# Loads, transposes and products at the beginning of a fused cross-attention and soft-MoE kernel, put in another order

**Profiler page.** One profiled execution on the slowest core, in us unless ns is written; L12 is line 12 of the kernel. 1 busy time (PEld: TensorE's weight loads), 2 busy tenths in 40 slices (PEclk: granted clock), 3 DMA queues, 4 the chain that ended last, 5 costly groups with the idle time before them and its releaser, 6 DMA issues.

```text
span 448.8 us, 7525 instructions
## 1 busy us (share of the span) xinstructions
PE 429.8 (96%) x3038; PEld 392.6 (87%) x3038; DVE 339.1 (76%) x620; ACT 247.1 (55%) x422; POOL 137.5 (31%) x75
## 2 busy tenths in 40 slices
PE   1899999999999999999999999999999999899997
PEld 1788899999999999889999998989999888898986
DVE  2367776887587768757898778988997999668871
ACT  1375556665665356554665566646755654633641
POOL 1408100503050005030624043264440343446740
PEclk9999999999999999999999999999999999999999
DMA  7162110111001001110020011000100000576000
GB/s 224 52 143 34 65 25 12 13 68 19 13 13 70 19 12 14 68 19 13 9 73 19 12 13 69 19 1 15 14 18 2 12 13 23 90 193 183 1 3 20
DMA packets 15110, 19.05 MB, mean 42 GB/s; under 512 B 3954, under 2 KB 10882, under 8 KB 15076
## 3 DMA queue, kind: packets, MB, share of 16 engines
q1 hardware_dynamic: 13604, 16.48, 14.8%
q10 hardware_dynamic: 1472, 2.10, 1.6%
HBM read 18.32 MB, written 0.26 MB: 41 GB/s over the span
## 4 chain that ended last, share of the span: by engine, by line
PE 77%; DVE 10%; ACT 5%; DMA 3%; issue 2%; POOL 2%; POOLq 1%; SPq 0%
PE turned L617 15%; PE scores L605 8%; PE acc L639 8%; PE acc L637 8%; PE acc L638 8%; PE scores L607 8%; PE scores L606 8%; PE misc L654 3%; PE misc L549 3%; DMA ctx_raw<-in_ctx_dram 3%; DVE small L1221 2%; PE misc L679 2%; DVE pT_l L1231 2%; PE misc L543 2%; ACT prob L995 2%
## 5 line engine op out<-in xcount | busy, mean ns | idle before, releaser
L988 ACT CAST pT_h<-turned 125x512 fp32r<-125x512 f32 x168 | 94.9, 589 | 122.4 <-PE turned L617 121.7
L1231 DVE TENSOR_TENSOR pT_l<-turned,pT_h 125x512 fp32r<-125x512 f32 x168 | 112.2, 686 | 59.5 <-ACT pT_h L988 58.8
L1221 DVE TENSOR_REDUCE small<-scores 128x1 f32<-128x500 f32 x168 | 109.2, 674 | 10.2 <-PE scores L607 10.1
L617 PE MATMUL turned<-ident,prob 128*125 128x128 f32 x672 | 94.7, 276 | 2.8 <-DVE pT_l L1231 2.6
L617 PEld LDWEIGHTS turned<-ident,prob 128*125 128x125 f32 x672 | 87.5, 187 | 10.5 <-DVE pT_l L1231 4.3
L637 PE MATMUL acc<-pT_h,ctx_nh 125*128 125x256 f32 (+1 forms) x288 | 94.6, 329 | 0.0
L995 ACT ACTIVATE prob<-scores,small 128x1500 f32<-128x1500 f32 x56 | 84.9, 1516 | 14.5 <-DVE small L1224 14.5
L639 PE MATMUL acc<-pT_h,ctx_nl 125*128 125x256 f32 (+1 forms) x288 | 86.5, 300 | 0.0
L638 PE MATMUL acc<-pT_l,ctx_nh 125*128 125x256 f32 (+1 forms) x288 | 86.3, 300 | 0.0
L605 PE MATMUL scores<-ctx_th,qk_h 128*128 128x500 f32 x168 | 68.2, 406 | 0.7 <-DVE qk_l L1214 0.3
L607 PE MATMUL scores<-ctx_th,qk_l 128*128 128x500 f32 x168 | 65.3, 389 | 0.0
(11 more groups left out here) (166 smaller groups left out, 537.3 us busy)
## 6 DMA issues: line engine op xcount, KB each, us to landing
ctx_raw<-in_ctx_dram SPq DMA_DIRECT2D x7, 750.0 KB
rbc<-rden_row SPq DMA_DIRECT2D x15, 128.0 KB, 3.4
rbc<-rden_row SPq DMA_DIRECT2D x8, 192.0 KB, 3.0
eb<-in_L_ffn_expert_b_dram SPq DMA_DIRECT2D x4, 256.0 KB, 6.1
ctx_raw<-in_ctx_dram SPq DMA_DIRECT2D x3, 250.0 KB
wq_sb<-in_L_xattn_Wq_dram ACTq DMA_DIRECT2D x1, 512.0 KB, 4.9
wk_sb<-in_L_xattn_Wk_dram ACTq DMA_DIRECT2D x1, 512.0 KB, 8.1
wv_sb<-in_L_xattn_Wv_dram ACTq DMA_DIRECT2D x1, 512.0 KB, 9.0
```

Of the source, the lines that this page charges most:

```text
L617: last = tr(turned[0:CK, m, 128 * c:128 * c + 128], prob[u][:, CK * j:CK * j + CK], ident[:, :])
L988: nc.scalar.copy(pT_h[0:CK, PLACES[g // NT % 2][t], CPB * k:CPB * k + CPB, :], turned[0:CK, (KB * u + k) % 2, :].rearrange("p (c r) -> p c ...
L1221: m = v.tensor_reduce(bankmax[:, u, k:k + 1], scores[:, k, 0:KW], AX.X, ALU.max)
L1231: v.tensor_tensor(pT_l[0:CK, place, dst, :], turned[0:CK, (KB * u + k) % 2, :].rearrange("p (c r) -> p c r", c=CPB), pT_h[0:CK, place, dst ...
```

**Starting point.**

- time, median of 3 (lowest to highest): 452.91 us (450.67 to 454.25)
- the profiled execution: its time, its span: 450.83 us, 448.8 us
- PE busy, share of the span: 429.8 us, 96%
- DVE, ACT, POOL busy: 76%, 55%, 31%
- chain that ended last: PE, DVE, ACT, DMA: 77%, 10%, 5%, 3%
- PE busy from 0 to 5, 5 to 10, 10 to 15, 15 to 20 us: 0.00, 1.94, 2.86, 4.81 us
- DMA, 5 to 10 and 10 to 15 us: 287 and 124 GB/s

**Reference program.**

```python
def attn(x, context, Wq, Wk, Wv, Wo):            # 16 heads of 64, x (8,56,128), context (8,1500,128)
    q, k, v = x @ Wq, context @ Wk, context @ Wv  # split into heads
    sim = einsum('bihd,bjhd->bhij', q, k) * SCALE
    return (softmax(sim) @ v) @ Wo
x = x + attn(layernorm(x), ctx_1024, Wq, Wk, Wv, Wo)
x = x + soft_moe_ffn(layernorm(x))                # 64 experts, 32 slots each
```

**Patch.**

- The loads of Wv and Wo move from ACT's DMA queue to the end of SP's first loads, behind the three of the first context.
- `copy_out` of Wq's and Wk's transposes is dealt out anew between ACT and DVE; wk is turned right behind wq, before the first context chunk.
- The products of head pairs go through `head_pairs`, which alternates the two row halves; the first pair of products comes before the third context chunk.
- The third and fourth products and the second qk round (`make_qk(0, 1, 1)`) go behind the scores of tile 0.
- The inverse root of the first layernorm is taken on GpSimd (`root`, with ALU.pow) in place of ACT.Sqrt and a reciprocal.
- `keep_busy(2)` issues two products of the identity with itself, 512 columns wide, ahead of the wait for wq and again ahead of that for wk. Nothing reads them.

```diff
@@ SP
                 sp.dma_start(ctx_raw[:, chunks, :], ctx_v[0][:, chunks, :]).then_inc(ctx0_in[k], 16)
+            sp.dma_start(wv_sb[:, :], Wv).then_inc(wvo_in, 16)
+            sp.dma_start(wo_sb[:, :, :], Wo.rearrange("(j p) n -> p j n", p=128)).then_inc(wvo_in, 16)
@@ GpSimd
             gp.memset(b_raw[:, :], 0.0).then_inc(bias_zero, 1)
+            root(0, 0, NQ)
             split_ctx(0, 0, first=True)
@@ PE
+            def head_pairs(wT, right, r, k0, k1):
+                for c in range(4):
+                    j = r // 2 * 4 + c
+                    first = mm(bank(k0)[:, 128 * c:128 * c + 128], wT[0:DH, j, :], right[0:DH, j, :],
+                               start=True, stop=True)
+                    if c == 3:
+                        first.then_inc(setup_pe, 1)
+                    second = mm(bank(k1)[:, 128 * c:128 * c + 128], wT[DH:128, j, :], right[DH:128, j, :],
+                                start=True, stop=True)
+                second.then_inc(setup_pe, 1)
             pe.wait_ge(ident_ready, 1)
+            def keep_busy(n):
+                for _ in range(n):
+                    mm(bank(ACC)[:, :].rearrange("p (c r) -> p c r", c=4), ident[:, :],
+                       ident[:, :].unsqueeze(1).broadcast_to([128, 4, 128]), start=True, stop=True)
+            keep_busy(2)
             pe.wait_ge(wq_in, 16)
             turn_weight(wq_sb, 0, S0)
             turn_weight(wq_sb, 1, S1)
+            keep_busy(2)
+            pe.wait_ge(wk_in, 16)
+            turn_weight(wk_sb, 0, S2)
+            turn_weight(wk_sb, 1, T0)
             turn_ctx(0, 0, 1, first=True)
...
             turn_ctx(0, 1, 0, first=True)
-            pe.wait_ge(wk_in, 16)
-            turn_weight(wk_sb, 0, S2)
-            turn_weight(wk_sb, 1, T0)
+            pe.wait_ge(setup_act, 3)
+            head_pairs(wqT, wkT, 0, T1, S0)
             pe.wait_ge(ctxT_lo, 1)
             turn_ctx(0, 2, 1, first=True)
+            pe.wait_ge(setup_act, 4)
             pe.wait_ge(setup_dve, 3)
-            head_products(wqT, wkT, 0, T1)
-            head_products(wqT, wkT, 1, ACC)
-            pe.wait_ge(setup_act, 2)
-            head_products(wqT, wkT, 2, T0)
-            pe.wait_ge(setup_act, 3)
-            pe.wait_ge(setup_dve, 4)
             pe.wait_ge(ctxT_lo, 2)
             make_qk(0, 0, 0)
-            pe.wait_ge(ctxT_lo, 3)
-            make_qk(0, 1, 1)
@@ PE, first tiles, behind the scores of tile 0
                         if t == 0:
-                            head_products(wqT, wkT, 3, T1)
+                            make_qk(0, 1, 1)
+                            pe.wait_ge(setup_dve, 1)
+                            head_pairs(wqT, wkT, 2, T0, T1)
                             pe.wait_ge(wvo_in, 32)
                             turn_weight(wv_sb, 0, ACC)
@@ ACT
-            act.dma_start(wv_sb[:, :], Wv).then_inc(wvo_in, 16)
-            act.dma_start(wo_sb[:, :, :], Wo.rearrange("(j p) n -> p j n", p=128)).then_inc(wvo_in, 16)
-            act.wait_ge(ln_var, 1)
-            nc.scalar.activation(lnvar[:, :], lnvar[:, :], ACT.Sqrt).then_inc(ln_std, 1)
...
+            copy_out(1, wqT[:, 0:4, :], S0)
             copy_out(2, wqT[:, 4:8, :], S1)
+            copy_out(3, wkT[:, 0:4, :], S2)
             hi_ctx(0, 0, 0, 1)
             hi_ctx(0, 0, 1, 0)
-            copy_out(5, wkT[:, 4:8, :], T0)
+            copy_out(6, wqk[:, 0:8:2, :], T1, SCALE)
             hi_ctx(0, 0, 2, 1)
-            copy_out(6, wqk[:, 0:8:2, :], T1, SCALE)
             hi_qk(0, 0, 0)
             hi_qk(0, 1, 1)
             copy_out(8, wqk[:, 8:16:2, :], T0, SCALE)
@@ DVE
-                if n == 0:
-                    dve.wait_ge(ln_std, 1)
-                    v.reciprocal(lnrs[:, :], lnvar[:, :]).then_inc(ln_rs, 1)
@@ DVE, first tiles, t == 0
+                            lo_qk(0, 1, 1)
                             copy_out(9, wqk[:, 9:16:2, :], T1, SCALE)
                             lo_qk(0, 2, 0)
@@ DVE
-            copy_out(1, wqT[:, 0:4, :], S0)
+            copy_out(4, wkT[:, 4:8, :], T0)
             lo_ctx(0, 0, 0, 1)
-            dve.wait_ge(setup_pe, 3)
+            dve.wait_ge(setup_pe, 5)
             v.tensor_copy(xnT[:, :], bank(ACC)[:, 0:TOK]).then_inc(setup_dve, 1)
             lo_ctx(0, 0, 1, 0)
-            copy_out(4, wkT[:, 0:4, :], S2)
+            copy_out(7, wqk[:, 1:8:2, :], S0, SCALE)
             lo_ctx(0, 0, 2, 1)
-            copy_out(7, wqk[:, 1:8:2, :], ACC, SCALE)
             lo_qk(0, 0, 0)
-            lo_qk(0, 1, 1)
```

More of the change, by code:

```diff
@@ L210, in xattn_softmoe_kernel @@
         ln_var = sem("ln_var")
-        ln_std = sem("ln_std")
         ln_rs = sem("ln_rs")
@@ L790, in half @@
                         if t == 0:
-                            head_products(wqT, wkT, 3, T1)
+                            make_qk(0, 1, 1)
+                            pe.wait_ge(setup_dve, 1)
+                            head_pairs(wqT, wkT, 2, T0, T1)
                             pe.wait_ge(wvo_in, 32)
                             turn_weight(wv_sb, 0, ACC)
-                            pe.wait_ge(setup_act, 4)
-                            pe.wait_ge(setup_dve, 5)
+                            pe.wait_ge(setup_act, 5)
+                            pe.wait_ge(setup_dve, 4)
                             pe.wait_ge(qk_lo, 1)
@@ L798, in half @@
                         if t == 1:
-                            pe.wait_ge(setup_act, 5)
+                            pe.wait_ge(setup_act, 6)
                             turn_weight(wv_sb, 1, ACC)
@@ L803, in half @@
                         if t == 2:
-                            pe.wait_ge(setup_dve, 6)
+                            pe.wait_ge(setup_dve, 5)
                             head_products(wvT, wo_sb, 0, ACC)
@@ L810, in half @@
                         if t == 3:
-                            pe.wait_ge(setup_act, 6)
+                            pe.wait_ge(setup_act, 7)
                             head_products(wvT, wo_sb, 1, ACC)
-                            pe.wait_ge(setup_dve, 7)
+                            pe.wait_ge(setup_dve, 6)
                             turn_ctx(1, 1, 0)
@@ L817, in half @@
                         if t == 4:
-                            pe.wait_ge(setup_dve, 8)
+                            pe.wait_ge(setup_dve, 7)
                             turn_ctx(1, 2, 1)
-                            pe.wait_ge(setup_act, 7)
+                            pe.wait_ge(setup_act, 8)
                     part = share(b, t)
```

**Estimate beforehand.** The start was taken as bound by the context's arrival, then one TensorE chain. First scores 4.4 us earlier less 1.5 given back made about -3 us from 452.9, so 449.8 us, 447.4 to 452.8 in 8 of 10 cases.

**Outcome.** Faster: a run takes 1.1% less time than it did.

The changed kernel takes 447.92 us (median of 4, 447.23 to 448.66) against 453.52 us before (median of 4, 450.67 to 454.25). The medians are 5.6 us apart; the ratio on record is 0.9888, 95% interval 0.984 to 0.9937.

What follows compares the result with a forecast made beforehand.

Steps and rivals of the forecast that it cites:

- The context arrives 2 to 3 us earlier: At the start, with Wv and Wo (1 MB) queued behind the context, it was estimated to arrive 2 to 3 us earlier.
- First scores 4.4 us earlier: Tile 0: wqk ready near 15.9 us, third head product (0.8) and second qk round (1.0) off the path, scores near 18.0.
- 1.5 us given back by ScalarE's copy ahead of the exp: First tile: third product's copy stands before the first exp; scores to exp 4.7 us against 3.2, second tile loses 1.5.
- up to 1 us more: Second tile: extra gain of up to 1 us if the qk round at 26.61 us had bound it before.
- A lead gained at the start reaches the end: Behind the first tiles TensorE is 96% busy, so a lead from the start should reach the end almost whole.
- The identity products should only fill waits: TensorE at the start: the added identity products were to fill waits only; the sum has no term for them.
- the strongest case that the prediction named against a gain: Late identity products delay wk's transposes and chain 2 us; late Wv/Wo, DVE and ScalarE take the rest: 453.5 us.
- A base of 452.9 us and a sum of -3: Whole kernel: -4.4 at the first scores plus 1.5 given back, about -3 us, giving 449.8 us.
- within 1%: Whole kernel's time within 1% of before: chance 0.77, against 0.2 for faster and 0.03 for slower by over 1%.
- Sqrt, its table load and the root on GpSimd are off the path: At the start, Sqrt and its table load were held to be off the path to the first scores.

**Why the prediction was right, and what it missed.**

The main cause of the measured 5.6 us is the order of the loads: with Wv and Wo queued behind the context, and nothing else changed, the kernel took 448.74 us against 454.11 in the same comparison (medians; 3.6 us apart by the means). The 5.6 us are in two pieces. The larger, 3.66 us, is the lead from the second tile to the last between the trace of the changed kernel (448.44 us) and that of a fast execution of the kernel before (450.83 us); 2.1 us of it came with the two moved loads alone. The smaller, about 2 us between the medians, is TensorE's clock. In 23 of 40 executions the kernel before took about 454 us; two traces of that group show the clock rising near 25.5 and near 26 us in place of 17, and every tile from the second on 3.1 to 3.3 us later. With identity products alone added to the old order, the kernel took 450.72 us and none of ten executions was in that group. The forecast was 449.8 us with a range of 447.4 to 452.8. The mechanism of the larger piece was forecast; the smaller was not foreseen, and that 447.92 us still lies within the range, 0.5 us from its end, is partly luck.

- **The context arrives 2 to 3 us earlier: right.** It was in at 14.47 us against 16.84, 2.4 us earlier. DMA moved 127 GB/s from 10 to 15 us in the changed kernel at a share of 0.37 of its engines' time, and 287 GB/s at a share of over 1 from 5 to 10 us in the one before: what is left of the context and of Wo behind 10 us does not fill the 16 engines. Wo's last part still landed at 17.3 us against 17.0: the new order moved the context ahead and cost the weights 0.3 us. The Trainium skill, page "DMA: Bandwidth & Descriptors", section "Why a DMA increments its semaphore by 16 and not by 1", says that a transfer is dealt to the largest number of engines up to 16 that divides the slowest dimension of both its sides; by that rule the 125 partitions of the context go to 5 of 16. The share of 0.37 agrees roughly (5 of 16 is 0.31); no run here changed the number of partitions.
- **First scores 4.4 us earlier, as the third head product and the second qk round leave the path to them: right in direction, somewhat small.** They were 5.14 us earlier (17.29 against 22.43). wqk was ready at 14.87 and not 15.9, because transposes took 0.6 us for four and not 1.06; I had kept the old durations.
- **1.5 us given back by ScalarE's copy ahead of the exp: right.** First scores to exp went from 3.21 to 4.76 us, and the lead fell from 5.14 to 3.71 us by the second tile. Of the "up to 1 us more", should a qk round have bound the second tile before, only 0.1 us came: at the exp the lead was 3.59 us. What I did not draw from it: moving the products and the second qk round behind the scores seems to gain nothing in sum. With them put back ahead, undisturbed executions took 446.65 to 447.02 us against 447.23 and 447.40.
- **A lead gained at the start reaches the end: right.** 3.75 us at the third tile, 3.66 at the last of 56.
- **"The identity products should only fill waits": this step failed.** The first of them took 3.78 us for two, the next 2.11 us: with these TensorE went from its lower to its higher clock (1.2 and 2.4 GHz), and wk's transposes took 0.66 us for four where they had taken 1.06. Without them the changed kernel took 448.33 us, about 1.0 us more than two undisturbed executions with them; its first scores were 1.26 us later, of which its trace puts 0.3 us on the slow transposes and 0.9 on a later arrival of the context. They did not hold up wk's transposes, the strongest case that the prediction named against a gain: the second pair was over at 9.28 us and wk landed by 9.37. I had read the granted clock of 1.00 in the profile before as a clock that was up, when its transposes, 1.10 us for four at 13.98 and 0.84 at 16.80, said otherwise. The Trainium skill, page "TensorE: Matmul & The Clock Gate", section "What's actually happening", says that the low clock is the default, that activity releases it, and that the moment varies from run to run; the traces agree (rise near 17 us in one execution of the kernel before and near 25.5 in another, near 7.5 in the changed one).
- **A base of 452.9 us and a sum of -3: the total came out lower, at 447.92.** The lead was 0.7 us larger than the sum. The rest came from the executions of about 454 us, which I took for scatter: the trace was of 450.83 us, the median 452.91, and that distance of 2 us was a sign that the trace was not of a typical execution. So "within 1%" was given the best chance (0.77), and the measured ratio is 1.1% below one, which had 0.2.
- **Sqrt, its table load and the root on GpSimd are off the path: right.** The root took 1.03 us on GpSimd, x normalised began at 8.40 us (8.15 before), and TensorE only needed it at 10.7.

That the lower clock makes the group at 454 us is shown by two traces and by the kernel with identity products. How much of the changed kernel's gain over the moved loads alone (1.5 us at the last tile) is clock and how much is order is not settled: without the identity products 0.3 us of it is left, but that trace is of an execution with the context 0.9 us later. Why the clock rises early in some executions of the kernel before and late in others stays open too.

**What to carry to other kernels.**

Queue first what the first matmul chain needs, and put weights that are needed 10 us later behind it: two moved lines gave 2.1 us between traces here, and more between medians. Before a trace is taken as the kernel, compare its own time with the median, and read TensorE's clock at the beginning from the duration of one repeated instruction, not from the granted clock. Cheap products in TensorE's waits can bring its clock up sooner, but do not by themselves hold it there: with waits of 1.41 and 1.79 us behind them the clock fell back to half in two traces, while behind a wait of 1.34 us in a third it did not.

**What the runs showed of the hardware that was not expected.**

- The same program differs by 3.1 to 3.3 us by the moment at which TensorE's clock first rises (near 17 us, or near 25.5 and 26 us), with 1.00 granted in the windows up to 30 us of all three traces.
- A fall after the rise is recorded: 0.50 from 15 to 25 us behind a wait of 1.79 us, and 0.83 in a stretch of 10 us near 385 us, behind a wait of 1.36 us, in an execution about 1.1 us longer than those without. The same wait of 1.36 us in another trace had no fall behind it.
- TensorE's clock rises behind transposes alone: without identity products it had done no other work when four transposes went from 1.04 us (at 12.01) to 0.62 (at 13.59).
- While the last of the context comes in, DMA is busy at only a third of its 16 engines (0.33 from 12 to 14.4 us in the changed kernel, 0.34 from 11 to 16 us before). Which load is ahead in the queues decides there: the context was in at 14.47 or 16.84 us, and Wo at 17.3 or 17.0.
- The arrival of the context with the same order of loads varied between 14.47 and 15.64 us over four traces (14.47, 14.54, 15.41, 15.64).
- A power of -0.5 on 112x4 elements took GpSimd 1.03 us; ScalarE's Sqrt had taken 0.20 us and VectorE's reciprocal 0.18.
